# Two streams' tokens loaded apart, the last residual sum in column halves, and a new order of issue in a two-layer gated-attention kernel

## The chip, the cores and the metric

One program on one core of a Trainium2 chip. The time is the device time of one launch in microseconds (us); lower is better. TensorE (PE) does the matrix products and the transposes, VectorE (DVE) and ScalarE (ACT) read the products out of PSUM and do the elementwise work, GpSimd (Pool) works on SBUF alone here, and SyncE (SP) issues the DMAs.

## The reference

Four streams (batch 4) of 256 tokens, 128 features, and a context of the same size. Two layers of gated residual blocks; each block is added with a factor tanh(g):

```
x = x + tanh(gx[0]) * slot_attention(layernorm(x), ctx)   # 3 iterations
x = x + tanh(gf[0]) * top2_linear_experts(layernorm(x))   # 8 experts
x = x + tanh(gx[1]) * cross_attention(layernorm(x), ctx)  # 16 equal heads
x = x + tanh(gf[1]) * top2_gelu_experts(layernorm(x))     # 8 experts, 512 wide
```

```
def slot_attention(slots, P):
    k, v = rmsnorm(P) @ Wk.T, rmsnorm(P) @ Wv.T
    for _ in range(3):
        q = rmsnorm(slots) @ Wq.T
        attn = softmax(einsum('bkd,bmd->bkm', q, k) * SCALE, axis=-2)
        attn = attn / (sum(attn, axis=-1) + 1e-6)
        slots = gru_cell(attn @ v, slots)
    return slots
```

The top-2 experts of the last block compute, for every token, all eight experts `gelu(x @ W1[e] + b1[e]) @ W2[e] + b2[e]` and weigh them with gates that are zero outside the two largest.

## The kernel before

The 1024 tokens lie as 8 tiles of 128, two to a stream; half h is four tiles, so half 0 holds streams 0 and 1. Every engine has a list of calls in the order in which it issues them, written out by hand at the end of its block: `hidden(s, i)` is stream s in iteration i of the slot attention, `up(n)` and `down(n)` are the two products of unit n of the last block. The engines meet only through semaphores; each stage of a stream waits for the call of another engine that feeds it, so an order that puts a call too early stops its engine until the input is there, and everything behind it on that engine.

The stages of one iteration are, on PE: `hidden` (recurrent gates), `rstd_rows` (the scale of each slot, from Pool's power, made into rows), `scores`, `state_gates`, `updates`, `update_columns`, `update_gates`, `candidate`. ACT does the exponentials, sigmoids and tanh, DVE the scaling, the low parts of split numbers and the GRU sums. Products that need it are made of three passes of a high and a low part (`h`, `l`). Iterations of four streams are interleaved, then the linear experts of streams 0 and 1, and their cross attention.

The last block has 64 units n = 32 h + 4 e + c (half h, expert e, quarter c of the 512 hidden columns). `up(n)` is three passes of 128x512 on PE, `gelu(n)` is two activations on ACT (`hh` rounded, and the full value into the buffer `c_tok`), `gelu_low(n)` on DVE is their difference `hl`, and `down(n)` adds three passes into the bank of the expert. PE issues `up(n)` and then `down(n-2)`. After the fourth unit of an expert k = 8 h + e, `gate_output(k)` on DVE multiplies the bank with the gates of this expert, which are in DRAM and are loaded, spread over the partitions, into one of four buffers `wbc` (256 KB each). The first half's units run while streams 2 and 3 still go through their linear experts and cross attention.

SP's queue at the end of its block: it stores the gates of half 0, loads the gates of experts 0 to 7, stores those of half 1, loads k = 8 to 11, then `store_half(0)`, which waits for DVE's `store_sum(0)` (output of the first half), then the loads of k = 12 to 15, then the two stores of the second half. `load_gates(k)` waits for `gate_output(k-4)`.

At the start PE runs warm-up products on a blank tile (`warm_up(9)`, two passes each), then transposes the context, forms `mq` (the product of the two slot weights, scaled by DVE L806), and transposes the two GRU weights (`whh`, `wih`). The layer norm statistics of x are formed by DVE per half (`first_stats(h)`), and Pool takes their powers (`first_rstd(h)`, `first_slot_rstd(h)`).

Names in the rows: `PS` is PSUM, `tok` the normalised tokens, `xh`/`xl` high and low parts of the columns, `rst` the scale of the slots, `late` the sum of the experts' outputs, `pn_tok` (late in the program) the output. L1197 is the transpose, L1202 to L1204 `up`, L1497 `down`, L1288 `hidden`, L721 the load of the gelu table, L1073 `gelu_low`, L1088 `gate_output`, L1097 `add_output`, L1112 `add_sum`, L1120 and L1127 `store_sum`.

## Time and profile before

| | us |
|---|---|
| median of 3 runs | 213.15 (213.02 to 213.46) |
| profiled execution, whole | 213.29 |
| its span | 211.4 |
| PE busy | 201.4 (95%) |
| ACT busy | 168.0 (79%) |
| DVE busy | 165.9 (78%) |
| Pool busy | 93.9 (44%) |

The span is the time from the first to the last instruction of the profiled execution; what is outside it is launch and end. A busy share is an average over the program: an engine at 78% may be full in one stretch and wait in another. So the table only ranks the engines; the stretches below tell which one ends last where.

### The profile page before, as it was taken

What the parts mean: (1) busy time and instruction counts of PE and PEld (TensorE: products, weight loads), DVE (VectorE), ACT (ScalarE), POOL (GpSimd) and SP (SyncE); (2) the same over time, 40 slices, a digit from 0 to 9 for tenths busy, and PEclk for the clock granted to TensorE, in tenths of its full rate; (3) what the DMA queues carried; (4) which work ended last, traced back from release to release, by engine and by line L of the source; (5) the groups of instructions that cost most, each with busy time, mean ns of one, the idle gap of its engine ahead of it and who ended that gap; (6) DMA issues with size and microseconds to landing.
All of it is one profiled execution on the core that took longest, in us unless ns stands there. A gap on an engine that the chain in (4) does not pass through costs nothing.

```text
span 211.4 us, 3700 instructions
## 1 busy us (share of the span) xinstructions
PE 201.4 (95%) x1101; PEld 167.2 (79%) x1101; DVE 165.9 (78%) x545; ACT 168.0 (79%) x406; POOL 93.9 (44%) x140
## 2 busy tenths in 40 slices
PE   8999999999999988969999999969999999999993
PEld 8687888998999767857888888758877888888882
DVE  2657867988899998789698998837878768776874
ACT  3697996887874878788658999898988788999990
POOL 4655899989995783110035853971230300000000
PEclk9999999999999999999999999999999999999999
DMA  4786420132240000000005200300000422410001
GB/s 129 200 188 197 113 74 0 54 93 82 78 139 10 2 0 5 0 0 3 0 31 194 83 0 0 99 0 3 0 0 0 131 71 79 125 48 2 0 3 50
DMA packets 15353, 12.07 MB, mean 57 GB/s; under 512 B 1694, under 2 KB 12246, under 8 KB 15334
## 3 DMA queue, kind: packets, MB, share of 16 engines
q1 hardware_dynamic: 15334, 11.84, 19.2%
q8 instruction: 9, 0.15, 0.3%
q14 instruction: 10, 0.08, 0.1%
HBM read 11.28 MB, written 0.56 MB: 56 GB/s over the span
## 4 chain that ended last, share of the span: by engine, by line
PE 80%; DVE 9%; ACT 6%; issue 3%; ACTq 0%; DVEq 0%
PE PS L1497 19%; PE PS L1202 9%; PE PS L1204 8%; PE PS L1203 8%; PE PS L1328 5%; PE PS L1303 4%; PE PS L1197 4%; PE PS L1288 2%; PE PS L1320 2%; PE PS L1321 2%; PE PS L1209 2%; PE PS L1440 2%; PE PS L1338 2%; PE PS L1340 1%; PE PS L1339 1%
## 5 line engine op out<-in xcount | busy, mean ns | idle before, releaser
L1073 DVE TENSOR_TENSOR hl<-c_tok,hh 128x512 fp32r<-128x512 f32 x63 | 44.8, 713 | 16.5 <-ACT c_tok L732 15.6
L729 ACT ACTIVATE hh<-PS,vec 128x512 fp32r<-128x512 f32 x63 | 43.6, 692 | 10.5 <-PE PS L1204 6.3
L732 ACT ACTIVATE c_tok<-PS,vec 128x512 f32<-128x512 f32 x63 | 43.3, 688 | 0.0
L1202 PE MATMUL PS<-xh,w1h 128*128 128x512 f32 x64 | 26.0, 407 | 2.5 <-ACT c_tok L732 1.8
L498 POOL TENSOR_TENSOR rs<-ve,neg_half 128x2 f32<-128x2 f32 x12 | 10.3, 859 | 36.4 <-DVE ve L949 36.2
L1204 PE MATMUL PS<-xh,w1l 128*128 128x512 f32 x64 | 25.2, 394 | 0.0
L1203 PE MATMUL PS<-xl,w1h 128*128 128x512 f32 x64 | 25.1, 393 | 0.0
L1497 PE MATMUL PS<-hh,w2h 128*128 128x512 f32 x60 | 24.6, 410 | 0.0
L1497 PE MATMUL PS<-hh,w2l 128*128 128x512 f32 x60 | 23.9, 398 | 0.0
L1497 PE MATMUL PS<-hl,w2h 128*128 128x512 f32 x60 | 23.7, 394 | 0.0
L1202 PEld LDWEIGHTS PS<-xh,w1h 128*128 128x128 f32 x64 | 12.0, 188 | 5.4 <-ACT c_tok L732 2.0
L538 POOL TENSOR_TENSOR late<-late 128x512 f32<-128x512 f32 x6 | 8.9, 1477 | 13.1 <-DVE late L1088 12.8
L1204 PEld LDWEIGHTS PS<-xh,w1l 128*128 128x128 f32 x64 | 12.0, 188 | 2.8
L1203 PEld LDWEIGHTS PS<-xl,w1h 128*128 128x128 f32 x64 | 12.1, 189 | 2.5
L1328 PE MATMUL PS<-pv,E 128*128 128x129 f32 x96 | 13.5, 283 | 0.0
L1497 PEld LDWEIGHTS PS<-hh,w2h 128*128 128x128 f32 x60 | 11.3, 188 | 2.7 <-DVE hl L1073 0.4
L1497 PEld LDWEIGHTS PS<-hh,w2l 128*128 128x128 f32 x60 | 11.2, 187 | 2.6
L1497 PEld LDWEIGHTS PS<-hl,w2h 128*128 128x128 f32 x60 | 11.3, 189 | 2.2
L1338 PE MATMUL PS<-xh,gxwh 128*128 128x256 f32 x36 | 12.4, 344 | 0.6 <-DVE xl L899 0.6
L877 DVE CUSTOM_DVE_ANT_0 E<-PS,zz,crs 128x256 f32<-128x256 f32 x24 | 10.6, 480 | 2.6 <-PE PS L1303 2.4
L1328 PEld LDWEIGHTS PS<-pv,E 128*128 128x128 f32 x96 | 11.8, 191 | 1.0 <-ACT pv L637 0.6
L628 ACT ACTIVATE E<-E,neg_max 128x256 f32<-128x256 f32 x24 | 11.9, 499 | 0.7 <-DVE neg_max L881 0.5
(261 smaller groups left out, 550.8 us busy)
## 6 DMA issues: line engine op xcount, KB each, us to landing
wbc<-gates_dram SPq DMA_DIRECT2D x16, 256.0 KB, 3.5
w1r<-in_L_ffn_W SPq DMA_DIRECT2D x8, 256.0 KB, 2.7
w2r<-in_L_ffn_W SPq DMA_DIRECT2D x8, 256.0 KB, 2.8
x_tok<-in_x SPq DMA_DIRECT2D x2, 256.0 KB, 3.4
c_tok<-in_ctx SPq DMA_DIRECT2D x2, 256.0 KB, 3.7
late<-in_L_xattn_Wo SPq DMA_DIRECT2D x1, 512.0 KB, 6.0
wbc<-in_L_ffn_We SPq DMA_DIRECT2D x1, 512.0 KB, 6.1
out_x<-pn_tok SPq DMA_DIRECT2D x1, 256.0 KB, 3.9
```

Source lines behind the costliest of these rows:

```text
L498: pool.tensor_tensor(rs[:, k, tiles(s)], ve[:, k, tiles(s)], neg_half[:, 0:MT], ALU.pow).then_inc(pool_done[s], 1)
L628: last = act.activation(E[:, t, :], E[:, t, :], ACT.Exp, bias=neg_max[:, t:t + 1], accum_out=row_sum[:, t:t + 1])
L729: act.activation(hh[n % NH][:, :], up_bank(n), ACT.Gelu, bias=b)
L732: act.activation(hx[n % 2], up_bank(n), ACT.Gelu, bias=b).then_inc(gelu_ready, 1)
L877: last = dve.tensor_tensor_reduce(E[:, t, :], SC(s)[:, m * S:(m + 1) * S], rst_rows[:, cols(s)], crs[:, t:t + 1], LOWEST, ALU.mult, ALU.ma ...
L1073: dve.tensor_tensor(hl[n % NH][:, :], hx[n % 2], hh[n % NH][:, :].bitcast(f32), ALU.subtract).then_inc(hl_ready, 1)
L1202: pe.matmul(bank, xhi, whi, start=True, stop=False)
L1203: pe.matmul(bank, xhi, wlo, start=False, stop=False)
L1204: return pe.matmul(bank, xlo, whi, start=False, stop=True)
L1328: last = pe.matmul(SC(s)[:, kt * (D + 1):(kt + 1) * (D + 1)], E[:, t, kt * P:(kt + 1) * P], pv[:, t, :], start=(m == 0), stop=(m == MT - 1))
L1338: pe.matmul(bank, gxwh[:, w], xh[:, cols(s)], start=start, stop=False)
L1497: last = pe.matmul(down_bank(k), w[:, e, c, :], x[n % NH][:, :], start=start, stop=stop)
```

## The change

The tokens of half 0 are loaded in two DMAs of 128 KB, one to a stream, where it was one of 256 KB. `first_stats`, `first_rstd` and `first_slot_rstd` take a part p = 0, 1, 2 (stream 0, stream 1, half 1) instead of a half; their operations on part 0 and 1 have two columns instead of four. One warm-up of two passes goes (9 to 8); the single one after `mq` now stands in `slot_query_keys`. `add_sum(1)` on DVE becomes `add_sum_half(0)` and `add_sum_half(1)`. The rest moves calls in the lists of all four compute engines.

```diff
-        ld_x, ld_c = [sem("ld_x0"), sem("ld_x1")], [sem("ld_c0"), sem("ld_c1")]
+        ld_x, ld_c = [sem("ld_x0"), sem("ld_x1"), sem("ld_x2")], [sem("ld_c0"), sem("ld_c1")]
...
-        WARM = 9
+        WARM = 8
...
+        def part(s):
+            return min(s, 2)
+
+        def part_tiles(p):
+            return half_tiles(1) if p == 2 else tiles(p)
...
-                sp.dma_start(x_tok[:, half_tiles(h), :], x_v[:, half_tiles(h), :]).then_inc(ld_x[h], 16)
+                for p in ((2,) if h else (0, 1)):
+                    sp.dma_start(x_tok[:, part_tiles(p), :], x_v[:, part_tiles(p), :]).then_inc(ld_x[p], 16)
...
-            def first_stats(h):
-                dve.wait_ge(ld_x[h], 16)
-                for t in range(HT * h, HT * h + HT):
+            def first_stats(p):
+                each = range(part_tiles(p).start, part_tiles(p).stop)
+                dve.wait_ge(ld_x[p], 16)
+                for t in each:
                     last = dve.bn_stats(st[:, 0, t, :], x_tok[:, t, :])
...
+            def add_sum_half(c):
+                t2 = slice(HT + MT * c, HT + MT * c + MT)
+                dve.wait_ge(oT_ps[1], 1)
+                dve.tensor_tensor(x_tok[:, t2, :], tiled(PS[:, 4, half(c)]), x_tok[:, t2, :], ALU.add).then_inc(x_added[1], 1)
...
-                    dve.wait_ge(x_added[h], 1)
+                    dve.wait_ge(x_added[h], c + 1)
...
-            context_columns(0); vec_a_(); slot_query_keys(); warm_up(1); state_transposes(); input_transposes(); slot_keys(0)
+            context_columns(0); vec_a_(); slot_query_keys(); slot_keys(0); state_transposes(); first_columns(0)
...
-            gate_output(8); gelu_low(41); gate_output(9); store_sum(0); gelu_low(42); gelu_low(43); add_output(9)
+            gate_output(8); gelu_low(41); add_sum(0); gate_output(9); gelu_low(42); add_output(9)
...
-            gate_output(11); gelu_low(50); add_output(11)
+            gate_output(11); gelu_low(50); store_sum(0); gelu_low(51); add_output(11); gelu_low(52); gelu_low(53)
...
-            gelu_low(62); gelu_low_half(0); gelu_low_half(1); add_sum(1); last_output(0); last_output(1)
-            store_sum(0, 1); store_sum(1, 1)
+            add_output(14); gelu_low(62); gelu_low_half(0); add_sum_half(0); gelu_low_half(1)
+            last_output(0); last_output(1); add_sum_half(1); store_sum(0, 1); store_sum(1, 1)
```

Other moves: `norm_columns(0,3)` on PE goes before the update gates of stream 3; on DVE `row_inverse(3,3)` goes before `scale_updates(2,3)`, and `row_inverse(1,1)` before `scale_updates(0,1)`; streams 3 and 2 change places in the linear experts; on ACT `normalise(3,2)` goes before `gelu(17)`; on Pool `we0_low` and `fold_wo` are issued later.

PE at the start, behind the context transposes and the product for `mq`. `ident,whh` and `ident,wih` are the transposes of the GRU weights, `ctxT,mq` is slot_keys(0), `ident,tok` are the first columns of a stream, `wihT,wv0` the value gates, `slots,whhT` hidden(s, 1). Before:

```order
L1209 MATMUL PS<-blank 128x128
L1197 MATMUL PS<-ident,whh 128x128 [waits mq_ready,ld_whh]
L1197 MATMUL PS<-ident,whh 128x128 x2
L1197 MATMUL PS<-ident,wih 128x128 [waits vecA_ready,ld_wih]
L1197 MATMUL PS<-ident,wih 128x128 x2
L1246 MATMUL PS<-ctxT,mq 128x512 [waits ctxT_ready,mq_ready]
L1197 MATMUL PS<-ident,tok 128x128 [waits dve_done0]
L1197 MATMUL PS<-ident,tok 128x128
L1197 MATMUL PS<-ident,tok 128x128 [waits dve_done1]
L1197 MATMUL PS<-ident,tok 128x128
L1233 MATMUL PS<-wihT,wv0 128x384 [waits ctxT_ready,ld_wv0,wihT_ready]
L1288 MATMUL PS<-slots,whhT 128x256 [waits act_done0,whhT_ready]
```

and after:

```order
L1221 MATMUL PS<-blank 128x128
L1259 MATMUL PS<-ctxT,mq 128x512 [waits ctxT_ready,mq_ready]
L1209 MATMUL PS<-ident,whh 128x128 [waits mq_ready,ld_whh]
L1209 MATMUL PS<-ident,whh 128x128 x2
L1209 MATMUL PS<-ident,tok 128x128 [waits dve_done0]
L1209 MATMUL PS<-ident,tok 128x128
L1209 MATMUL PS<-ident,wih 128x128 [waits vecA_ready,ld_wih]
L1209 MATMUL PS<-ident,wih 128x128 x2
L1209 MATMUL PS<-ident,tok 128x128 [waits dve_done1]
L1209 MATMUL PS<-ident,tok 128x128
L1301 MATMUL PS<-slots,whhT 128x256 [waits act_done0,whhT_ready]
```

slot_keys(0) has moved to the front, and the value gates have left the stretch (they stand 15 rows below hidden(0,1)).

ACT before the first gelu. `pe_done2` and `pe_done3` release the stages of streams 2 and 3, `dve_done0` and `dve_done1` the two `normalise` calls (`tok<-x_tok`) whose columns feed unit 0. Before:

```order
L642 ACTIVATE xh<-PS 128x256 [waits pe_done2]
L711 ACTIVATE zz<-PS 128x2x256 [waits pe_done1]
L642 ACTIVATE xh<-PS 128x256 [waits pe_done3]
L673 ACTIVATE tok<-x_tok,nmr,rs 128x128 [waits dve_done0]
L646 ACTIVATE PS<-PS,b_gate 128x256 [waits pe_done2]
L721 ACT_TABLE_LOAD
L721 ACTIVATE gelu_col<-inv_d 128x1 [waits consts]
L673 ACTIVATE tok<-x_tok,nmr,rs 128x128 [waits dve_done1]
```

and after:

```order
L650 ACTIVATE xh<-PS 128x256 [waits pe_done2]
L719 ACTIVATE zz<-PS 128x2x256 [waits pe_done1]
L729 ACT_TABLE_LOAD
L729 ACTIVATE gelu_col<-inv_d 128x1 [waits consts]
L681 ACTIVATE tok<-x_tok,nmr,rs 128x128 [waits dve_done0]
L654 ACTIVATE PS<-PS,b_gate 128x256 [waits pe_done2]
L650 ACTIVATE xh<-PS 128x256 [waits pe_done3]
L686 ACTIVATE xh<-PS 128x256 [waits pe_done0]
L681 ACTIVATE tok<-x_tok,nmr,rs 128x128 [waits dve_done1]
```

The table load and the small activation behind it have moved ahead of both `normalise` calls.

DVE in the last block's second half, from gate_output(11), which waits for `ld_gates3`. `hl<-c_tok,hh` is a gelu_low, `late<-PS,late` an add_output. Before:

```order
L1088 SCALAR_TENSOR_TENSOR PS<-PS,vec,wbc 128x512 [waits ld_gates3,h_used]
L1073 TENSOR_TENSOR hl2<-c_tok,hh2 128x512 [waits gelu_ready]
L1097 TENSOR_TENSOR late<-PS,late 128x512 [waits y2_added,y1_gated]
L1073 TENSOR_TENSOR hl3<-c_tok,hh3 128x512 [waits gelu_ready]
L1073 TENSOR_TENSOR hl0<-c_tok,hh0 128x512 [waits gelu_ready]
L1073 TENSOR_TENSOR hl1<-c_tok,hh1 128x512 [waits gelu_ready]
L1088 SCALAR_TENSOR_TENSOR PS<-PS,vec,wbc 128x512 [waits ld_gates0,h_used]
L1073 TENSOR_TENSOR hl2<-c_tok,hh2 128x512 [waits gelu_ready]
```

and after:

```order
L1097 SCALAR_TENSOR_TENSOR PS<-PS,vec,wbc 128x512 [waits ld_gates3,h_used]
L1082 TENSOR_TENSOR hl2<-c_tok,hh2 128x512 [waits gelu_ready]
L1134 TENSOR_TENSOR pn_tok<-PS,x_tok 128x512 [waits x_added0,lT_ps0]
L1082 TENSOR_TENSOR hl3<-c_tok,hh3 128x512 [waits gelu_ready]
L1106 TENSOR_TENSOR late<-PS,late 128x512 [waits y2_added,y1_gated]
L1082 TENSOR_TENSOR hl0<-c_tok,hh0 128x512 [waits gelu_ready]
L1082 TENSOR_TENSOR hl1<-c_tok,hh1 128x512 [waits gelu_ready]
L1097 SCALAR_TENSOR_TENSOR PS<-PS,vec,wbc 128x512 [waits ld_gates0,h_used]
L1082 TENSOR_TENSOR hl2<-c_tok,hh2 128x512 [waits gelu_ready]
```

`pn_tok<-PS,x_tok` is store_sum(0), which has moved down to this place; before, it stood on DVE twelve rows above gate_output(11), right behind gate_output(9). The add_output behind gate_output(11) is one gelu_low later.

## Rows read from the trace of the kernel before

**Rows 1.** The page's busy time of each engine.

```profile
PE 201.4 (95%) x1101; PEld 167.2 (79%) x1101; DVE 165.9 (78%) x545; ACT 168.0 (79%) x406; POOL 93.9 (44%) x140
```

**Rows 2.** Stretches: length, busy and count of each engine, clock, DMA share, GB/s.

```profile
30.00:61.00 31.00, 30.94 (x211) 28.11 (x209) 25.74 (x103) 24.68 (x79) 29.42 (x36) 1.00 0.24 73
...
57.40:82.30 24.90, 23.34 (x146) 19.88 (x145) 23.91 (x104) 17.68 (x57) 19.04 (x35) 1.00 0.12 38
...
82.30:95.20 12.90, 11.10 (x80) 9.41 (x78) 10.19 (x43) 10.60 (x33) 1.44 (x3) 1.00 0.00 1
...
142.00:204.00 62.00, 62.00 (x290) 50.08 (x290) 47.26 (x98) 54.21 (x91) 5.48 (x4) 1.00 0.14 39
```

**Rows 3.** Timeline to 11 us: start, length, instruction, [idle before, releaser].

```profile
1.04 4.21 PE L1209 MATMUL PS<-blank 128*128 128x128 f32 x18 [1.04 <-DVE blank L797]
...
1.22 0.49 SPq L339 DMA_DIRECT2D c_tok<-in_ctx  x1
...
4.77 0.31 ACT L587 ACTIVATE E<-c_tok 128x128 f32<-128x128 f32 x1 [2.76 <-DMA c_tok<-in_ctx]
...
7.05 0.35 DVE L806 TENSOR_SCALAR mq<-PS,vec_a 128x128 f32<-128x128 f32 x1 [0.47 <-PE PS L1217]
...
7.55 0.52 PE L1197 MATMUL PS<-ident,whh 128*128 128x128 f32 x3 [0.39 <-DVE mq L806]
...
9.51 0.66 ACT L609 ACTIVATE slots<-PS 128x256 f32<-128x256 f32 x2 [0.53 <-PE PS L1197]
...
9.53 0.81 PE L1233 MATMUL PS<-wihT,wv 128*128 128x384 f32 x2
...
10.06 0.69 ACT L581 ACTIVATE kqT<-PS,vec_a 128x512 f32<-128x512 f32 x1
...
10.18 0.59 PE L1288 MATMUL PS<-slots,whhT 128*128 128x256 f32 x2
```

**Rows 4.** Timeline, 90.3 to 95.3 us.

```profile
90.52 0.39 ACT L642 ACTIVATE xh<-PS 128x256 fp32r<-128x256 f32 x1 [1.83 <-PE PS L1197]
...
91.69 1.28 ACT L721 ACT_TABLE_LOAD   x1
...
94.28 0.74 DVE L978 TENSOR_TENSOR xl<-PS,xh 128x256 fp32r<-128x256 f32 x2
...
95.17 0.47 PE L1202 MATMUL PS<-xh,w1h 128*128 128x512 f32 x1 [0.75 <-DVE xl L978]
```

**Rows 5.** Timeline, at 141.7 us.

```profile
141.72 0.50 PE L1202 MATMUL PS<-xh,w1h 128*128 128x512 f32 x1 [1.76 <-ACT c_tok L732]
```

**Rows 6.** Timeline of SP at 177, of DVE and PE from 188 to 195.

```profile
176.77 0.39 SPq L388 DMA_DIRECT2D out_x<-pn_tok  x1
...
177.20 2.26 SPq L383 DMA_DIRECT2D wbc<-gates_dram  x2
...
188.38 0.68 DVE L1097 TENSOR_TENSOR late<-PS,late 128x512 f32<-128x512 f32 x1
...
192.56 0.75 DVE L1088 SCALAR_TENSOR_TENSOR PS<-PS,vec,wbc 128x512 f32<-128x512 f32 x1
...
193.34 0.69 DVE L1073 TENSOR_TENSOR hl<-c_tok,hh 128x512 fp32r<-128x512 f32 x1
...
194.63 0.39 PE L1497 MATMUL PS<-hh,w2h 128*128 128x512 f32 x1
```

**Rows 7.** DMA issues: us to landing; the load issued at 177.20, that at 187.76.

```profile
wbc<-gates_dram SPq DMA_DIRECT2D x1, 256.0 KB, 4.0
...
wbc<-gates_dram SPq DMA_DIRECT2D x1, 256.0 KB, 3.1
```

**Rows 8.** Timeline of DVE, from 206 us.

```profile
206.54 0.68 DVE L1112 TENSOR_TENSOR x_tok<-PS,x_tok 128x512 f32<-128x512 f32 x1
...
207.14 0.87 DVE L1107 SCALAR_TENSOR_TENSOR late<-PS,vec,wbc 128x256 f32<-128x256 f32 x2
...
208.21 0.82 DVE L1127 TENSOR_TENSOR pn_tok<-PS,x_tok 128x256 f32<-128x256 f32 x2 [0.20 <-PE PS L1197]
```

More of the change, by code:

```diff
@@ L768, in _ @@
-            update_gate(2, 3); candidate(2, 3); update_gate(3, 3); candidate(3, 3)
-            for n in range(0, 4):
+            context_squares(0); context_columns(0); slot_keys(0); state_weights(); first_slots(0); first_slots(1)
+            hidden(0, 1); rstd_rows(0, 1); hidden(1, 1); rstd_rows(1, 1); context_squares(1); input_weights()
+            exps(0, 1); vectors(); slot_values(0, 1); context_columns(1); exps(1, 1); value_gates(); slot_values(1, 1)
+            slot_keys(1); update_columns(0, 1); first_slots(2); attn_weights(); gates(); reset_gate(0, 1)
@@ new lines, in _ @@
+            normalise_odd(1, 2); scale_scores(3, 3); attn_max(1); row_inverse(3, 3); scale_updates(2, 3)
+            add_attention(0); norm_stats(0, 3); update_low(2, 3); scale_updates(3, 3); norm_offset(0, 3)
+            add_attention(1); norm_stats(1, 3); normalise_odd(0, 3); update_low(3, 3); reset_state(2, 3)
+            norm_offset(1, 3); normalise_odd(1, 3); candidate(2, 3); norm_low(0, 3); reset_state(3, 3); norm_low(1, 3)
+            candidate(3, 3); keep_slots(2, 3); new_part(2, 3); keep_slots(3, 3); new_slots(2, 3); router_bias(0)
@@ L1168, in _ @@
             gate_output(3); gelu_low(17); attn_max(2); attn_max(3); gelu_low(18); gelu_low(19); gate_output(4)
-            for n in range(20, 23):
-                gelu_low(n)
-            add_attention(3); norm_stats(3, 3); gelu_low(23); add_attention(2); norm_offset(3, 3); gelu_low(24)
-            norm_stats(2, 3); gelu_low(25); norm_offset(2, 3); normalise_odd(3, 3); normalise_odd(2, 3); gelu_low(26)
-            gate_output(5); gelu_low(27); norm_low(3, 3); norm_low(2, 3); gelu_low(28); gelu_low(29); router_bias(1)
@@ new lines, in _ @@
+            add_attention(3); norm_stats(3, 3); gelu_low(25); norm_offset(2, 3); norm_offset(3, 3)
+            normalise_odd(3, 3); gelu_low(26); normalise_odd(2, 3); gate_output(5); gelu_low(27); norm_low(2, 3)
+            norm_low(3, 3); gelu_low(28); gelu_low(29); router_bias(1); gelu_low(30); router_top(1); gelu_low(31)
+            router_gates(1); gelu_low(32); gelu_low(33); gate_columns(1); gate_output(6); gelu_low(34); gelu_low(35)
+            gate_output(7)
+            for n in range(36, 41):
+                gelu_low(n)
@@ new lines, in _ @@
+            candidate(1, 3); norm_columns(0, 1); state_gates(3, 2); updates(3, 2); route_logits(0); slot_tokens(1)
+            attn_keys(1); update_columns(3, 2); update_gates(2, 2); candidate(2, 2); attn_values(1)
+            norm_columns(1, 1); experts(0, 0, 0); experts(0, 0, 1); update_gates(3, 2); route_logits(1)
+            experts(0, 1, 0); experts(0, 1, 1); experts(1, 0, 0); candidate(3, 2); hidden(2, 3); mean_squares(2, 3)
+            experts(1, 0, 1); experts(1, 1, 0); experts(1, 1, 1); rstd_rows(2, 3); scores(2, 3); state_gates(2, 3)
```

264 lines of the change are left out of this document (123 added, 141 removed).

## The prediction

> **What bounds the kernel now.** I read the page's busy times first, then the stretches, then the rows of the stretches in which TensorE is not full. TensorE (PE) is busy 201.4 us of 211.4, the next engines 168.0 and 165.9 [rows 1]. What the change can win lies in the 10 us in which PE is idle and in the work that stands behind them. The stretches [rows 2] say where: from 30 to 61 us PE is idle for 0.06 us, and over the 62 us of the last feed-forward part for nothing. Reordering can win nothing there and only lose. From 57.4 to 82.3 VectorE (DVE) is busy 23.91 of 24.90 us and PE 23.34: this stretch is bound by DVE, whose instructions the change leaves as they are. From 82.3 to 95.2 neither is full (PE 11.10, DVE 10.19, ACT 10.60 of 12.90): a chain of latencies that ends when the first unit of the feed-forward part starts. The other idle time is at the start (PE waits for data), around 140 us (ACT's two table loads), and in the last 5 us.
>
> I make the sum against the profiled execution, 213.29 us (span 211.4 and about 1.9 around it); the median of the runs is 213.15, so 0.14 is taken off at the end.
>
> **1. The start.** The change adds one DMA issue (0.49 us for the context load's own [rows 3]) ahead of the context load, which reached ACT at 4.77. The two half loads carry the same bytes as the one did, so I let the context land between 0 and 0.45 us later. The bound below is 0 since nothing is taken away ahead of it. Two of the 18 warm-up passes go (4.21/18 = 0.23 each), so PE is free at about 4.8 instead of 5.25 and starts on the context up to 0.3 later than before. That delay then meets the 0.39 us that PE idles before the `whh` transposes, waiting for `mq` (7.05, 0.35), which hangs on the product of two small weights and not on x [rows 3]. What PE does next is new: slot_keys(0) comes straight after `mq`, and the value gates (9.53 to 10.18, so 0.65 of PE's time) come later. ACT must read slot_keys(0) (0.69) before it copies the transposed weights. I count: keys 7.55 to 8.42, ACT 8.6 to 9.2, ACT's weight copies and first slots (0.66 for two) to about 9.96, hidden(0) on PE at 10.06, against 10.18 before [rows 3]. But at 10.18 PE had 0.65 us of value gates done that are now still to do, so PE's work is some 0.5 behind. The earlier power for streams 0 and 1 does not help: the statistics of x were ready before ACT had its slots. Behind it, row_inverse(1) stands ahead of scale_updates(0) on DVE, so update_columns(0) waits once for about 0.36.
> Set against this, Pool is busy 29.42 of 31.00 us from 30 to 61 [rows 2], and where PE waits a moment for one of Pool's powers, an earlier PE would have waited longer: a part of a debt vanishes there, and Pool's order is eased (the low parts of a weight go to later). I keep **+0.2** at 57 us. Bounds: +0.5 (nothing absorbed), −0.2 (the head gains its 0.12 and Pool's waits go too).
>
> **2. 57 to 82 us.** DVE has the same instructions in a slightly different order and is 96% full (23.91/24.90 [rows 2]). **0**, but the debt of +0.2 is carried through. Bounds ±0.3, the size of a single wait that DVE has left (0.99 us idle in all).
>
> **3. The handover to the feed-forward part (82 to 95 us).** ACT's table load of 1.28 us (91.69) stood between two links of the chain. Behind it come a small activation and normalise(1,3), whose transposes on PE feed ACT's xh and DVE's xl (94.28, 0.74 for two), which releases unit 0 at 95.17 after 0.75 idle [rows 4]. ACT had been idle 1.83 us before 90.52 [rows 4]; the change puts the table load there (right after weight_columns(1)), where it costs nothing as long as it is issued before 89.2. It goes, but what is late next is DVE: its xl for stream 1, the candidates and norm_low all fall into the same 3 us, and DVE's scale_updates(2,3) has become later by 0.12 (row_inverse(3,3) stands ahead of it now). PE's gates of stream 3 are also asked for before norm_columns(1,3). Following the links by their durations, xl of norm_low(1) ends at 94.65 to 94.75 instead of 95.02, and unit 0 starts at 94.75 to 94.85: **−0.4**. Bounds: 0 (DVE takes all of it) and −0.9, half of the 1.80 us that PE idles in this stretch.
>
> **4. The feed-forward part up to 142.** The stream order is exchanged (3 before 2 in places) and normalise(3,2) goes before gelu(17) on ACT. PE has one long wait there, 1.76 us up to 141.72 for ACT [rows 5], where ACT loads two tables and does the attention's exponentials; normalise(3,2) is still released by DVE's normalise_odd behind a gate product, so the wait stays. **+0.05**, bounds −0.3 and +0.3.
>
> **5. The gate loads.** This is the step that the diff does not show at first sight. The store of the first half waits for store_sum(0). On SP's queue the gate loads of experts 12 to 15 stand behind that store. Before, DVE finished store_sum(0) at about 176.7, SP issued the store at 176.77 and load 12 at 177.20, and it landed 4.0 us later at 181.2, 11 us before its user: gate_output(12) at 192.56 [rows 6, 7]. After the change store_sum(0) takes the place that a 0.68 us sum has at 188.38, so it ends at 189.06. The store goes out at 189.1 and load 12 at 189.5. With the 4.0 us of its own row it lands at 193.5. DVE's order puts gate_output(12) ahead of gelu_low(54). The gate product starts at 193.6 instead of 192.56 (1.0 late), takes 0.75, then gelu_low(54) takes 0.69 (before at 193.34), and PE's down(54), which stood at 194.63 behind a gelu_low that ended at 194.03, now starts at about 195.0. **+0.4**: of the lateness of 1.0 us the slack of 0.6 is gone first. Bounds: 0 if load 12 lands as load 15 did (3.1 us, at 192.6), and +0.9 if it takes half a us more than the 4.0. I take 4.0 since in that row, too, the store of the half stood just ahead of it and another load behind.
> [...] The two rows of equal size, 3.1 and 4.0 us, do not fit one fixed price, and I go by the rows.
>
> **6. The tail.** add_sum(1) (0.68 us at 206.54) becomes two halves of about 0.41 (the row of two 128x256 sums reads 0.82). The first stands between the two last gelu_low halves, where DVE waits a moment for ACT, and delays gelu_low_half(1) by an estimated 0.1; then last_output starts when PE's last pass is done, 207.14 before, about 207.2 now. The second lies beside PE's last transposes, which start once last_output (0.87 for two) is half done, but must end before the store sums at 208.21 [rows 8]. **+0.08**, bounds −0.1 and +0.15.
>
> **Sum:** 0.2 + 0 − 0.4 + 0.05 + 0.4 + 0.08 = +0.33; 213.29 + 0.33 − 0.14 = **213.5 us**.
>
> **The rivals.**
> A. The forecast, with sizes off by a few tenths: 213.2 to 213.8.
> B. The gate load lands in time (3.1 to 3.5 us after its issue) and the rest is as forecast: −0.1, 213.1. For it: load 15 took 3.1. Against: it needs 3.0 us to cost nothing at DVE and 3.6 to cost nothing at PE, and load 12 took 4.0.
> C. Faster: load 12 in time, and the handover gives −0.9 because every freed wait on ACT reaches PE. −0.9 + 0.05 + 0.08, with a start debt that the stalls absorb, is −0.8: 212.4. For it: PE idles 1.80 us in that stretch, and ACT's 1.28 us load stood before the last link [rows 2, 4]. Against: DVE is busy 10.19 of 12.90 there, and the last links are DVE's.
> D. Slower by the gate load alone: the loads 13 to 15, which before were spread over 11 us, now queue behind it at once. If load 12 takes 5.0 us, gate_output(12) starts at 194.6, PE's down(54) at 196.0: +1.35 instead of +0.4, 214.4. It decides from a landing over 3.6 us after the issue (192.56 + 0.6 − 189.5), and costs a us for each us. For it: 4.0 with only one load behind, against 3.1 for one with nothing behind it or before it [rows 7]. Against: what is queued later should not hold up what is queued first.
> E. TensorE's clock. The granted clock reads 1.00 in all stretches, yet the warm-up passes of 128 columns come 0.23 us apart, those of the `whh` group (0.52 for three) at a shorter pitch: PE changes from its lower level (1.2 GHz) to the upper (2.4 GHz) early on, after warm-ups without a gap. With two passes fewer and the context later, PE idles up to 0.5 us at 4.6 to 5.1. If the rise comes 3 us later for it, that stretch of full PE work runs at half the rate: +1.5, 214.7 with what the waits there hide. Nothing in the rows excludes it. The Trainium skill, TensorE: Matmul & The Clock Gate, Part 1, says that the chip starts throttled, activity releases it, and the number of slow passes varies from run to run. That would also let a rise stay where it is.
>
> **How the numbers follow.** A .38, B .12, C .28, D .12, E .10. C is the only one that wins clearly, and its chance is this large since steps 1 to 3 rest on links followed through three engines, where an error of 0.5 us either way is easy. A change of under 0.2% (0.43 us) can't be told from none: the band is 212.7 to 213.6. A gives .20 within, .16 above and .02 below it; B .10 within and .02 below; C .24 below and .04 within; D and E lie above. Faster .28, same .34, slower .38. The range from 212.0 to 214.8 holds the centres of all cases; C's lower end and the upper parts of D and E are left out, about 2 in 10. The likeliest case's own range is 213.2 to 213.8.
>
> **What would show it.** Step 1: hidden(0) on PE at about 10.1 and the third transposition group of streams at the same time within 0.3; the first `whh` pass, if E holds, at the pitch of the warm-ups. Step 3: no table load between 91 and 93 us, and unit 0 starting 0.2 earlier than 95.17 in all (the debt of 0.2 and the gain of 0.4). Step 5: gate_output(12) on DVE with an idle time before it that the gate load ends, about 0.9 us, and a PE wait of 0.4 us before down(54), which is the only wait in the 62 us. Step 6: end of the last sum about 0.1 later behind the last pass of PE. The prediction is wrong if unit 0 starts earlier than 94.5 (C), if no wait stands before down(54) (B), or if PE shows a wait over 0.2 us anywhere else from 142 to 204 us.

## The result: 217.3 us, 4.2 slower, and the profile after

The changed kernel takes 217.32 us (median of 4 runs, 216.7 to 217.4), the kernel before in the same runs 213.09 (212.86 to 213.46). The ratio is 1.019, with a 95% interval of 1.0169 to 1.021. I had forecast 213.5 with a range from 212.0 to 214.8: the sign of the likeliest case was right, the size and the range were wrong. The profiled execution of the changed kernel took 216.7, span 214.6.

The page's busy times and the waits of TensorE over the whole program (total, times, longest) answer to [rows 1]:

```profile
PE 202.2 (94%) x1099; PEld 165.5 (77%) x1099; DVE 171.0 (80%) x548; ACT 168.4 (78%) x406; POOL 96.3 (45%) x144
...
PE PS L1214 <- ACT c_tok L740: 1.5, 1, 1.5
PE PS L1394 <- issue: 1.3, 1, 1.3
...
PE PS L1510 <- DVE hl L1082: 0.6, 1, 0.6
```

PE does the same work. DVE, whose instructions hardly changed, is busy 5 us longer: some of its instructions take longer (`out_bias` 1.8 in all, the gelu_lows 1.0, `dl<-m` 0.7), and that is the first trace of the cause. PE's waits have new rows, L1394 (`attn_values`) and L1510 (`down`) among them. To find where the 3.2 us of span were lost I compared the start on PE of each call that both kernels have:

```
                        before   after   difference
hidden(0,2)              23.98   23.89     -0.1
updates(2,2)             57.37   57.13     -0.24
attn_values(0)           60.58   61.69     +1.1  (its place in the order is also later)
scores(2,3)              76.78   78.92     +2.1
up(0)                    95.17   96.94     +1.8
up(17)                  129.38  131.66     +2.3
up(50)                  185.58  188.02     +2.4
down(54)                194.63  197.85     +3.2
up(63)                  203.70  207.00     +3.3
last transposes         208.15  211.27     +3.1
```

The start is no loss in this pair of executions, which is chance: at updates(2,2) the nine profiled executions with the old start lie 0 to 0.6 us ahead of 57.37 (median 0.4), and the one in this table is the latest of them; the eight with the new start and no other delay ahead of this point lie between 0.24 ahead and 0.33 behind (median 0). So the new start is about 0.4 later. The stretch from 57 to 82 us, which I had priced at nothing, loses 2.3; the handover gives 0.3 back; the last block up to 131 us loses 0.5, and down(54) 0.9.

The stretches of the changed kernel (columns as in [rows 2]):

```profile
57.40:82.30 24.90, 21.87 (x135) 18.06 (x133) 23.87 (x96) 15.65 (x51) 16.18 (x30) 1.00 0.08 23
82.30:95.20 12.90, 11.72 (x81) 10.05 (x81) 10.50 (x48) 10.88 (x34) 2.81 (x4) 1.00 0.01 2
...
142.00:204.00 62.00, 59.92 (x279) 47.69 (x277) 45.64 (x95) 53.47 (x89) 8.92 (x7) 1.00 0.13 39
```

In the first row DVE is as full as before (23.87) but gets through 96 instructions where it had done 104. The busy share shows a full engine in both kernels; the count shows that it got less done. The timeline of DVE, Pool and PE at 59 us shows why:

```profile
59.13 2.38 POOL L467 TENSOR_TENSOR we0l<-wbc,we0h 128x1024 fp32r<-128x1024 f32 x1
59.17 0.29 DVE L975 TENSOR_TENSOR bias_row<-PS,bo_bc 128x128 f32<-128x128 f32 x1
59.49 2.10 DVE L976 TENSOR_SCALAR out_bias<-bias_row,tg 128x128 f32<-128x128 f32 x1
61.51 0.47 DVE L950 BATCH_NORM_STATS2 st<-x_tok 128x6 f32<-128x128 f32 x2
...
59.78 0.60 PE L1386 MATMUL PS<-ctxT,wkq 128*128 128x256 f32 x2
61.69 0.68 PE L1394 MATMUL PS<-wvo,ctxT 128*128 128x128 f32 x4 [1.31 <-issue]
```

DVE's L976 multiplies a 128x128 tile from SBUF into SBUF. In the kernel before it took 0.29 us; here it takes 2.10 and ends at 61.59, just as Pool's `we0_low` (59.13 + 2.38 = 61.51) is through. PE's `attn_values(0)` waits for it. No semaphore joins the DVE and the Pool instruction; the trace calls DVE busy.

There is a second such place. Pool's `split_down(6)` (`w2h`, `w2l`) now stands between `route_weights(3)` and `route_gates(3)`, and beside it DVE's `dl<-m`, two elements a partition, takes 0.78 us where it took 0.18 in the run tail (below):

```profile
115.02 1.62 POOL L490 TENSOR_TENSOR w2l<-w2r,w2h 128x512 fp32r<-128x512 f32 x1
...
115.88 0.78 DVE L997 TENSOR_TENSOR dl<-m 128x2 f32<-128x2 f32 x1
```

The gate load, as forecast in its mechanism. Timelines of SP, DVE and PE and the DMA issue (to be read against [rows 6, 7]):

```profile
191.53 0.39 SPq L396 DMA_DIRECT2D out_x<-pn_tok  x1
191.96 1.96 SPq L391 DMA_DIRECT2D wbc<-gates_dram  x4
...
wbc<-gates_dram SPq DMA_DIRECT2D x1, 256.0 KB, 4.4
...
196.45 0.76 DVE L1097 SCALAR_TENSOR_TENSOR PS<-PS,vec,wbc 128x512 f32<-128x512 f32 x1 [1.37 <-DMA wbc<-gates_dram]
...
197.85 0.50 PE L1510 MATMUL PS<-hh,w2h 128*128 128x512 f32 x1 [0.62 <-DVE hl L1082]
```

### The profile page after: what moved, and what is told of

It is laid out like the page before. It is cut to its first block, busy times and chain, and to the rows that moved or that the text cites. A ratio compares the mean times of both kernels' runs of the same rounds, so it can differ in the third digit from the quotient of the medians.

```text
span 214.6 us, 3704 instructions
## 1 busy us (share of the span) xinstructions
PE 202.2 (94%) x1099; PEld 165.5 (77%) x1099; DVE 171.0 (80%) x548; ACT 168.4 (78%) x406; POOL 96.3 (45%) x144
## 4 chain that ended last, share of the span: by engine, by line
PE 65%; DVE 15%; ACT 8%; issue 6%; DMA 4%; POOL 1%; SPq 1%; DVEq 0%; ACTq 0%; POOLq 0%
PE PS L1510 15%; PE PS L1214 7%; PE PS L1216 7%; PE PS L1215 7%; PE PS L1316 4%; PE PS L1341 4%; PE PS L1209 3%; PE PS L1301 2%; DMA wbc<-gates_dram 2%; PE PS L1333 2%; PE PS L1334 2%; PE PS L1351 2%; DMA c_tok<-in_ctx 1%; ACT c_tok L740 1%; DVE st L950 1%
## 5 line engine op out<-in xcount | busy, mean ns | idle before, releaser
L1082 DVE TENSOR_TENSOR hl<-c_tok,hh 128x512 fp32r<-128x512 f32 x63 | 45.8, 729 | 13.8 <-ACT c_tok L740 13.1
L1510 PE MATMUL PS<-hh,w2h 128*128 128x512 f32 x60 | 25.4, 424 | 0.7 <-DVE hl L1082 0.6
L1510 PE MATMUL PS<-hh,w2l 128*128 128x512 f32 x60 | 23.8, 396 | 0.0
L1510 PE MATMUL PS<-hl,w2h 128*128 128x512 f32 x60 | 23.6, 394 | 0.0
L1510 PEld LDWEIGHTS PS<-hh,w2h 128*128 128x128 f32 x60 | 11.3, 188 | 4.7 <-DVE hl L1082 2.8
L1510 PEld LDWEIGHTS PS<-hh,w2l 128*128 128x128 f32 x60 | 11.3, 188 | 2.6
L1510 PEld LDWEIGHTS PS<-hl,w2h 128*128 128x128 f32 x60 | 11.3, 189 | 1.8
L1316 PE MATMUL PS<-slots,kqT 128*128 128x256 f32 x48 | 12.2, 381 | 0.0
```

Source lines behind the costliest of these rows:

```text
L1082: dve.tensor_tensor(hl[n % NH][:, :], hx[n % 2], hh[n % NH][:, :].bitcast(f32), ALU.subtract).then_inc(hl_ready, 1)
L1316: last = pe.matmul(SC(s)[:, m * S:(m + 1) * S], kqT[:, t * P:(t + 1) * P], slots[:, cols(s)], start=True, stop=True)
L1510: last = pe.matmul(down_bank(k), w[:, e, c, :], x[n % NH][:, :], start=start, stop=stop)
```

## The experiments

All times are medians; the kernel before, measured beside each of them, took 213.0 to 213.1. Two theories stood against each other. P: Pool's long operation holds DVE's SBUF-to-SBUF operations. O: the new order of PE and DVE from 57 to 82 us is itself worse. A third, G, is the gate load of step 5.

**a_psum**, the hold taken away on DVE's side, no instruction moved:

```diff
-                link(dve.tensor_tensor(bias_row[:, :], GB(0)[:, D:2 * D], bo_bc[:, :], ALU.add))
-                dve.tensor_scalar(out_bias[:, :], bias_row[:, :], tg[:, 1:2], None, ALU.mult).then_inc(ob_ready, 1)
+                link(dve.tensor_tensor(GB(0)[:, D:2 * D], GB(0)[:, D:2 * D], bo_bc[:, :], ALU.add))
+                dve.tensor_scalar(out_bias[:, :], GB(0)[:, D:2 * D], tg[:, 1:2], None, ALU.mult).then_inc(ob_ready, 1)
```

> The changed kernel, in which DVE's bias row is kept in the PSUM bank it is read from (in place) instead of in SBUF; order and instruction counts stay. Theory P (DVE's SBUF-to-SBUF tensor_scalar L976 was held for the whole of Pool's we0_low, 2.10 us instead of 0.29): L976 is back at about 0.3 us, PE's 1.48 us stall before attn_values(0) goes, and the time falls by 1.5 to 1.8 us against the changed kernel, to about 215.6. Theory O (the new order of DVE and PE between 57 and 82 us is what costs): L976 may get short, but PE waits elsewhere for the same calls, and the time stays at 217.0 to 217.4.

Measured 216.6 (216.1 to 217.8). Its DVE and Pool timeline:

```profile
60.08 0.35 DVE L972 TENSOR_SCALAR out_bias<-PS,tg 128x128 f32<-128x128 f32 x1
60.35 0.47 DVE L946 BATCH_NORM_STATS2 st<-x_tok 128x6 f32<-128x128 f32 x2
60.86 0.25 DVE L950 BATCH_NORM_AGGREGATE mv<-st 128x2 f32<-128x6 f32 x2
61.14 0.99 DVE L954 TENSOR_SCALAR ve<-mv 128x2 f32<-128x2 f32 x1
...
59.70 2.41 POOL L467 TENSOR_TENSOR we0l<-wbc,we0h 128x1024 fp32r<-128x1024 f32 x1
```

Reading from PSUM, the multiplication runs beside the same Pool operation in 0.35 us. The two kinds behind it, `BATCH_NORM_STATS2` and `BATCH_NORM_AGGREGATE`, have SBUF on both sides too and are not held. But `ve<-mv`, a tensor_scalar from SBUF into SBUF with two elements a partition, is: 0.99 instead of 0.17, until Pool is through at 62.1. The mechanism is P's; the gain was about half of what I expected. In the trace the stretch from 57 to 82 us costs 1.4 instead of 2.3, since the hold passed on to the next operation that can be held.

**a_pool**, the hold taken away on Pool's side, by moving `we0_low()` up:

```diff
-            we0_high(); slot_rstd(2, 2); split_down(3); split_up(4); slot_rstd(3, 2); split_down(4); split_up(5)
-            split_down(5); we0_low(); norm_rstd(0, 1)
+            we0_high(); slot_rstd(2, 2); we0_low(); split_down(3); split_up(4); slot_rstd(3, 2); split_down(4); split_up(5)
+            split_down(5); norm_rstd(0, 1)
```

> The changed kernel with Pool's we0_low moved up, to directly behind slot_rstd(2,2) (about 48.5 us), so that near 59.5 us Pool runs split_down(5), whose two operations are 0.6 and 1.3 us long. Theory P (a two-port DVE operation waits for the end of the Pool operation that runs when it starts): out_bias takes at most 0.6 to 0.9 us instead of 2.10, no other DVE operation is held for 1 us (in a_psum the hold of 0.8 went over to the next such operation), and the time is 1.2 to 1.8 us below the changed kernel, about 215.7. Rival O: 217.

Measured 218.6 (216.6 to 219.3; two runs at 216.6 and 217.0, four from 218.5 up): a miss. out_bias fell to 0.74 us as expected, but `slot_rstd(3,2)` stood behind the 2.4 us and its power came later, at 55.19:

```profile
53.96 1.27 POOL L483 TENSOR_TENSOR w1l<-w1r,w1h 128x512 fp32r<-128x512 f32 x1
55.19 0.69 POOL L502 TENSOR_TENSOR rst<-mse,neg_half 128x2 f32<-128x2 f32 x1
```

PE's rstd_rows(3,2) started at 55.94, where it had started at 54.52. Pool is too full here (29.42 of 31.00 us [rows 2]) to take 2.4 us more ahead of a power.

**a_later**, `we0_low()` moved down to where Pool idled:

```diff
-            split_down(5); we0_low(); norm_rstd(0, 1); route_scale(0); split_up(6)
+            split_down(5); norm_rstd(0, 1); route_scale(0); we0_low(); split_up(6)
```

> The changed kernel with Pool's we0_low moved down instead of up: behind norm_rstd(0,1) and route_scale(0), where Pool idled up to 2.2 us before route_weights(0) and DVE has no SBUF-to-SBUF operation in a row that PE waits for at once. Theory P: out_bias on DVE takes 0.3 us, slot_rstd(3,2) is not delayed as it was in a_pool, and the time is 1.0 to 1.8 us below the changed kernel, 215.5 to 216.3. If another DVE operation is held by it between 62 and 66 us: 216.8 to 217.4. Rival O: 217.3.

Measured 215.88 (215.6 to 217.0), 1.4 below the changed kernel. Its DVE and Pool timeline:

```profile
59.89 0.28 DVE L972 TENSOR_SCALAR out_bias<-bias_row,tg 128x128 f32<-128x128 f32 x1
...
62.28 2.38 POOL L467 TENSOR_TENSOR we0l<-wbc,we0h 128x1024 fp32r<-128x1024 f32 x1
```

Same DVE instruction, same operands, same order on DVE, PE and ACT: 0.28 instead of 2.10, by a move on Pool alone.

**b_hold and b_hold2**, the hold put into the kernel before, at two places:

```diff
-            slot_rstd(1, 2); we0_low(); fold_wo()
-            split_up(5); split_down(5); split_up(6)
+            slot_rstd(1, 2); fold_wo()
+            split_up(5); split_down(5); we0_low(); split_up(6)     # b_hold
+            split_up(5); we0_low(); split_down(5); split_up(6)     # b_hold2
```

> The kernel before with only Pool's we0_low moved down to directly ahead of split_up(6), so that it starts at 58.8 to 59.6 us, just ahead of DVE's out_bias at 59.74. Theory P: out_bias or the SBUF-to-SBUF operation next to it takes 1.3 to 2.3 us instead of 0.29 and the kernel is 1.0 to 1.8 us slower, 214.1 to 214.9. Rival (in this order DVE has slack there, or the hold belongs to the changed order): 213.0 to 213.3.

> The kernel before with only Pool's we0_low moved down to directly ahead of split_down(5), where in b_hold's trace Pool came free at 59.31 us; DVE's out_bias tensor_scalar starts at 59.70 there. Theory P: it takes about 2.1 us instead of 0.3 (until we0_low is through at 61.8), PE waits before attn_values(0), and the kernel is 1.2 to 1.8 us slower than before, 214.4 to 214.9 (some of it, up to 0.3, from we0_low being late for PE's experts, as in b_hold). Rival: no more than b_hold's 213.7.

b_hold took 213.72: Pool reached `we0_low` only at 61.23, when out_bias had run in 0.30; it missed its moment there, and the time lies between the two expectations. The 0.6 us have two sources, both from Pool's list that is now later. Pool's power for `td` ended 2.5 us later and ACT waited 0.70 for it, which made PE's norm_columns(1,1) 0.4 late. And another DVE instruction was held, 0.88 us where the kernel before has 0.16, which made update_gates(3,2) 0.63 late:

```profile
64.84 0.88 DVE L985 TENSOR_TENSOR dl<-m 128x2 f32<-128x2 f32 x1
...
64.43 1.27 POOL L475 TENSOR_TENSOR w1l<-w1r,w1h 128x512 fp32r<-128x512 f32 x1
```

b_hold2 took 214.46, ratio 1.0068 (1.0054 to 1.0081):

```profile
58.94 2.40 POOL L459 TENSOR_TENSOR we0l<-wbc,we0h 128x1024 fp32r<-128x1024 f32 x1
...
59.34 2.08 DVE L964 TENSOR_SCALAR out_bias<-bias_row,tg 128x128 f32<-128x128 f32 x1
```

The hold is back, in the other kernel, with the same 2.1 us; the time is 1.4 higher. In this trace PE is 0.40 ahead of the kernel before up to 57 us, starts attn_values(0) 0.94 behind it and stays 1.1 behind to the end.

**a_store, b_late**, the gate load. a_store puts the store back in the changed kernel:

```diff
-            gate_output(9); gelu_low(42)
+            gate_output(9); store_sum(0); gelu_low(42)
...
-            gelu_low(50); store_sum(0); gelu_low(51)
+            gelu_low(50); gelu_low(51)
```

and b_late makes it late in the kernel before:

```diff
-            gate_output(9); store_sum(0); gelu_low(42)
+            gate_output(9); gelu_low(42)
...
-            gelu_low(50); add_output(11); gelu_low(51)
+            gelu_low(50); store_sum(0); gelu_low(51); add_output(11)
```

> The changed kernel with store_sum(0) moved back to directly behind gate_output(9). Theory G (the gate loads queued behind the late store cost): gate_output(12) on DVE no longer waits 1.37 us for its load, PE's stall of 0.9 us before down(54) goes, time 0.9 us less than the changed kernel, about 216.4. Rival: DVE work moved ahead delays a gelu_low at 177 us and gives the gain back, 217.3.

> The kernel before with store_sum(0) moved to behind gelu_low(50) and nothing else (add_output(11) one gelu_low later, as in the changed kernel). Theory G: load 12 is issued 0.4 us behind the store and takes 4.0 to 4.4 us, gate_output(12) waits 1.0 to 1.4 us and PE 0.4 to 0.9 before down(54): 213.5 to 213.9, against 213.1. Rival (the load lands in 3.1 to 3.5 when the loads behind it aren't in its way): 213.1.

a_store took 216.77. The wait at down(54) was gone, but at 178 us DVE had add_sum, gate_output and store_sum in a row ahead of gelu_low(42), and PE's down(42) waited 0.4 us for it and came 0.55 later than in the changed kernel. So about half of the gain was given back where the expectation's rival had put it. b_late took 214.31 (213.9 to 214.9), 1.3 over the kernel before, more than I had expected:

```profile
wbc<-gates_dram SPq DMA_DIRECT2D x1, 256.0 KB, 5.0
...
194.32 0.76 DVE L1085 SCALAR_TENSOR_TENSOR PS<-PS,vec,wbc 128x512 f32<-128x512 f32 x1 [1.95 <-DMA wbc<-gates_dram]
```

The load took 5.0 us here and 4.4 in the changed kernel, where it had taken 4.0 with one load behind it [rows 7]. Over all traces it took 4.4 to 5.0 with the store ahead and three loads behind (five kernels), 4.3 to 4.7 with two behind (four), and 3.7 to 4.3 with one (eleven).

**a_both and a_fix**, both mends in the changed kernel; on Pool as in a_later (a_both) or as in a_pool (a_fix), and on DVE:

```diff
-            gelu_low(50); store_sum(0); gelu_low(51)
+            gelu_low(50); gelu_low(51)
...
-            gelu_low(44); gelu_low(45)
+            gelu_low(44); store_sum(0); gelu_low(45)
```

> The changed kernel with we0_low behind route_scale(0) (a_later, 215.9) and store_sum(0) behind gelu_low(44). Theory: the two losses add: 0.9 to 1.1 below a_later, 214.8 to 215.0. Rival (they share a cover): 215.6 or more.

> The changed kernel with both mends: we0_low moved up as in a_pool, store_sum(0) behind gelu_low(44). Theory (the hold and the gate load are two separate losses that add): 1.5 plus 0.9 below the changed kernel, 214.6 to 215.0, and what is left over the kernel before (1.5 to 1.9) is the order from 57 to 131 us. Rival (they share a cover): 215.7, as a_pool alone.

a_both took 214.65 (214.3 to 216.2), 1.2 below a_later: the two losses add. a_fix took 216.27, outside both of its expectations; it has a_pool's late power in it.

**mid, mid_dve, a_mid**, the order from 57 to 95 us. mid is the kernel before with the changed order in this stretch, we0_low early and the bias row in PSUM; mid_dve has the changed order there on DVE alone; a_mid is a_both with the old order from 57 to 88 on all engines, Pool's split_down(6) at its old place among it. The first lines of DVE's list in mid:

```diff
-            add_slots(0); update_low(1, 3); norm_stats(0, 1); row_inverse(3, 2); out_bias_(); scale_updates(2, 2); reset_state(1, 3)
+            add_slots(0); update_low(1, 3); scale_updates(2, 2); row_inverse(3, 2); out_bias_(); norm_stats(0, 1); reset_state(1, 3)
```

> The kernel before, with the changed order only between 57 and 95 us on all engines (and the bias row in PSUM). Theory P: without Pool's hold the middle costs little: PE reached scores(2,3) about 0.5 us later than the hold explains, and the handover gives 0.3 back, so +0.2, 213.3. Theory O: the order itself costs 1.8 us or more, 214.9.

> The kernel before with only DVE's changed order from 57 to 95 us; PE, ACT and Pool as before. If DVE's order alone makes the 0.8 us that mid lost: 213.9. If it is PE's order (stages asked for too early) or that both have to fit: 213.0 to 213.4, or far more than 214 where DVE waits for products that PE still makes in the old order.

> The changed kernel with store_sum(0) behind gelu_low(44), the order of the kernel before from 57 to 88 us on all engines, and Pool as in head3; start, handover and last block are the changed ones. Theory: the middle's order is the rest of the loss, 0.8 us and more below a_both: 213.2 to 214.0. Rival (start and last block cost as much): 214.5.

mid took 214.0, ratio 1.0046 (1.0033 to 1.006): 1.0 us, between the two theories, so O is right in part. By its trace 0.9 of this is lost by scores(3,3) at 82 us; PE's waits there are 0.7 for ACT's `tok`, where it had 0.5, and 0.4 for `xc`, which it had not, with two short holds of DVE in the stretch (`ve<-mv` 0.54 instead of 0.29, `nmr<-mv,rs` 0.55 instead of 0.15 beside Pool's cast of split_down(6), which the mixing put there). The order alone is cheaper than that: in the traces of a_later and a_both, where out_bias is not held, PE loses 0.5 to 0.6 between updates(2,2) and scores(3,3). mid_dve took 217.4 (216.5 to 218.4): DVE's new order without PE's waits for products that PE makes in the old one. The two fit together and can't be judged apart. a_mid took 213.8 (213.4 to 216.2), 0.85 below a_both, as expected. But not all of it is won before 88 us: from up(0) to up(17) a_mid loses 0.1 and a_both 0.6, with the same calls of PE, ACT and DVE in that stretch. What differs there is Pool's split_down(6) and the hold of `dl<-m` beside it (0.61 us longer in a_both). This is read from traces; no run moves split_down(6) alone.

**head, head3, head2**, the changed start with the old order from 57 us on, with three orders of Pool. head has the changed one, head2 that of the kernel before, and head3:

```diff
-            slot_rstd(2, 2); split_down(3); split_up(4); slot_rstd(3, 2); split_down(4); split_up(5); split_down(5); we0_low()
+            slot_rstd(2, 2); we0_low(); split_down(3); slot_rstd(3, 2); split_up(4); split_down(4); split_up(5); split_down(5)
```

> The changed kernel's start (the split loads, eight warm-ups, its order on all engines up to 57 us) and from there the order of the kernel before, with the bias row in PSUM as in a_psum so that Pool's late we0_low can't hold DVE. The second half's residual sum stays in two halves. Theory: the start is worth -0.2 to -0.3 us of schedule at 57 us, so 212.8 to 212.9 against 213.1 of the kernel before; if TensorE's clock rises as late as it does in the kernel before, nothing or +0.2. Rival (the start was a loss that the one profile hid by an early clock): 213.5 or more.

> As head (changed start to 57 us, then the order before), with the bias row in SBUF as in the original, and Pool's we0_low behind slot_rstd(2,2) with split_up(4) put behind slot_rstd(3,2), so that neither a power is late nor DVE held for 2.4 us. Theory P: one group of runs, 213.0 to 213.5; the upper group of head (214.5 to 215.4) is gone. Rival (the groups have another cause in the start): two groups again.

> As head (changed start to 57 us, then the order before), but Pool has the order of the kernel before from its first center_tokens on, so we0_low is early. Theory P: in head, runs fell in two groups, 213.2 to 213.7 and 214.5 to 215.4, as DVE's operations started before or after Pool's 2.4 us we0_low; with it gone there is one group, 212.9 to 213.4. Rival (the groups come from the clock or the loads of the start): two groups here too.

head took 213.57, head3 213.51 (ratio 1.0037, 1.0018 to 1.0055): the start costs 0.4 us in the median. That misses my expectation for head. head3's profiled execution, one of its fastest, is level with the kernel before from 57 us (up(0) 0.04 earlier). Of twelve runs of head3, nine lie from 213.3 to 213.7 and three from 214.85 to 215.0, and head has four of twelve above 214.5; in a_mid it is five of twelve. With we0_low out of DVE's way in head3 the group is still there, so that hold isn't its cause, and no kernel with the old start has it (mid, tail, hand, hand_half, b_late, both b_hold; mid_dve's runs are spread too, but there the clock fell). What happens in those runs no profile caught; it stays open. head2 (216.9, far outside its expectation) showed something else. Pool's old order doesn't fit the new start, PE waited 1.4 us for a power at 48 us, and then its clock fell. The stretches of head2, with the granted clock as the third number from the right:

```profile
48.00:50.00 2.00, 0.56 (x4) 0.45 (x4) 0.91 (x3) 1.18 (x4) 1.86 (x3) 0.91 0.00 0
50.00:52.00 2.00, 2.00 (x10) 2.00 (x10) 0.05 (x1) 0.69 (x2) 1.89 (x3) 0.50 0.00 0
52.00:54.00 2.00, 2.00 (x10) 1.60 (x10) 1.26 (x6) 0.00 (x0) 1.95 (x4) 0.74 0.47 131
54.00:56.00 2.00, 2.00 (x16) 1.70 (x14) 1.72 (x8) 1.64 (x7) 1.08 (x3) 1.00 0.44 131
```

PE does 10 products in 2 us where it does 16 two us later, at a granted clock of 0.50, the lower of its two levels (1.2 GHz). The wait costs 1.6 us and the clock about as much again (against head PE was 0.2 late before the wait, 1.8 at rstd_rows(1,3) and 3.5 at hidden(3,2)). The other runs bear this out: two of head2 with a mean granted clock of 0.998 and 1.0 took 215.5 and 215.7, three with 0.988 or 0.989 took 216.9 to 217.0.

**tail**, the changed order from 95 us with `store_sum(0)` early:

> The kernel before up to 95 us, then the changed order on all engines, except that store_sum(0) stands behind gelu_low(44), so that the gate loads are early and DVE has no three sums in a row (in a_store PE waited 0.8 us for that). In the changed kernel PE lost 0.5 us from 96 to 131 us and 0.1 later. Theory: the order of the last block costs 0.5 to 0.7, 213.6 to 213.8. Rival (these losses came from stages that were late already when they were entered): 213.1.

Measured 213.4, ratio 1.0012 (1.0002 to 1.0022): 0.3 us, less than expected. Pool's split_down(6) kept its old place in tail, and from up(0) to up(17) it loses 0.1 where the changed kernel loses 0.5.

**hand, hand_half**, what was good in the change: the handover's order on PE, ACT and DVE (ACT's line is shown), and in hand_half also the last residual sum in halves:

```diff
-            weight_columns(1); update_columns(3, 3); normalise(0, 3); reset_gate(2, 3); load_gelu(); normalise(1, 3); reset_gate(3, 3)
+            weight_columns(1); load_gelu(); normalise(0, 3); reset_gate(2, 3); update_columns(3, 3); norm_high(0, 3); normalise(1, 3)
...
-            gelu_low_half(0); gelu_low_half(1); add_sum(1); last_output(0); last_output(1)
+            gelu_low_half(0); add_sum_half(0); gelu_low_half(1); last_output(0); last_output(1); add_sum_half(1)
```

> The kernel before with the changed order only in the handover (PE from attend(1), ACT from weight_columns(1), so with the gelu table load early, DVE from scale_scores(3,3), all up to the first unit); Pool as before. Theory: unit 0 starts 0.3 to 0.4 us earlier, 212.6 to 212.8. Rival (DVE's order eats what ACT gives): 213.0 to 213.2.

> The kernel before with the changed order in the handover (as hand, 212.95) and with the second half's residual sum in two halves at the end as in the changed kernel. In head3 PE's last transposes started 0.15 to 0.2 us earlier than in the kernel before with everything ahead of them equal. Theory: 0.1 to 0.2 below hand, 212.8 or less, and faster than both kernels. Rival (the gain is only in the last transposes and the stores end no earlier): 212.95.

hand took 212.95, ratio 0.9991 (0.998 to 1.0002), too little to tell from nothing, between the two expectations; in its trace PE's lead, 0.57 from the start on, grows to 0.81 at up(0), so the handover gave 0.25. hand_half took 212.66 (212.2 to 213.1), ratio 0.998 (0.997 to 0.9991): faster than both kernels. Its end on DVE:

```profile
204.99 0.42 DVE L1115 TENSOR_TENSOR x_tok<-PS,x_tok 128x256 f32<-128x256 f32 x1
205.38 0.42 DVE L1075 TENSOR_TENSOR hl<-c_tok,hh 128x256 fp32r<-128x256 f32 x1
205.97 1.04 DVE L1104 SCALAR_TENSOR_TENSOR late<-PS,vec,wbc 128x256 f32<-128x256 f32 x2 [0.17 <-PE PS L1502]
206.93 0.41 DVE L1115 TENSOR_TENSOR x_tok<-PS,x_tok 128x256 f32<-128x256 f32 x1
207.26 0.77 DVE L1129 TENSOR_TENSOR pn_tok<-PS,x_tok 128x256 f32<-128x256 f32 x2
```

The first half-sum fills the gap before the last gelu_low, last_output starts 0.17 us after PE's last pass of the first half ended, and the second half-sum lies under the transposes. In the kernel before, that pass ended at 206.75, but DVE had begun the whole sum (0.68) at 206.54, and last_output had to wait for it until 207.14 [rows 8]. In hand_half's trace the last store is issued 0.14 us earlier than in hand's for this.

## Why the prediction was wrong, step by step

The parts, from the changed kernel back to the kernel before: Pool's hold on out_bias 1.4 (a_later), the gate load 1.2 (a_both against a_later), the order from 57 to 88 us with split_down(6) 0.9 (a_mid against a_both), and 0.7 between a_mid and the kernel before. The first three and the last add up to 4.2 by construction. The last has a check of its own: start +0.4 (head3), last block's order +0.3 (tail) and the handover −0.1 (hand) give 0.6.

- Step 2 (57 to 82 us, "**0**", bounds ±0.3) is the step that failed. I saw DVE 96% full with the same instructions and took their durations as fixed. But a busy row is time held, not work done: one instruction grew by 1.8 us, and taking its hold away gave 1.4 us of the time back (a_later). The diff said that `we0_low` is issued later on Pool, and I wrote it down under the start as an easing. The step left out what on DVE runs beside a 2.4 us Pool operation that reads SBUF. The kernel before had signs of it. From its page and its timeline of DVE and Pool:

```profile
L1073 DVE TENSOR_TENSOR hl<-c_tok,hh 128x512 fp32r<-128x512 f32 x63 | 44.8, 713 | 16.5 <-ACT c_tok L732 15.6
...
132.38 1.32 POOL L538 TENSOR_TENSOR late<-late 128x512 f32<-128x512 f32 x1 [0.94 <-DVE late L1088]
...
133.13 1.11 DVE L1073 TENSOR_TENSOR hl<-c_tok,hh 128x512 fp32r<-128x512 f32 x1
```

A gelu_low with a mean of 713 ns takes 1.11 us where a Pool operation, begun first, ends 0.57 us into it. The Trainium skill, SBUF — State Buffer, "Who interferes with whom", says that a DVE instruction in a two-port mode, which a `tensor_scalar` can enter, and one with two inputs in SBUF contend with a GpSimd operation for a pair of ports, that whoever comes first keeps it for the whole instruction, and that one with at most one SBUF input outside these modes does not contend. The traces agree for out_bias and for gelu_low and `dl<-m`, which have two inputs in SBUF: out_bias took 0.35 us with its input in PSUM (a_psum), 0.28 with Pool's operation moved away (a_later) and 2.08 with it moved beside it (b_hold2). They do not show it beside Pool's power (below). The rest of the stretch's loss, 0.5 to 0.6 in the traces of a_later and a_both, was the reordered chain itself, which I had not followed call by call as I had the handover.
- Step 5 (gate load) was right in mechanism and place; its size, +0.4, was off. I took 4.0 us from the load's own row; it took 4.4 in the changed kernel's trace, which is the shortest of the five with this queue (5.0 the longest), and down(54) came 0.9 later in that trace. Over all runs it was 1.2, near rival D's price of 1.35 for a load of 5.0. The time to landing grew when four loads were issued in a row behind the store where it had been two, so D's argument held and my argument against it did not.
- Step 3 (handover): −0.4 forecast, −0.3 in the trace (2.04 late at scores(3,3), 1.77 at up(0)); hand shows 0.25 in the trace and 0.14 in the medians. Right in kind, below the forecast size.
- Step 1 (start): +0.2 forecast, +0.4 in head3's median and in the traces at 57 us, inside its bounds. hidden(0) started at 9.46 in the changed kernel's trace, not at 10.06, so the count by hand missed there. I had not allowed for two groups of runs.
- Step 4: +0.05 forecast; the trace shows 0.5 between up(0) and up(17). 0.1 of it is there in tail and a_mid too, the rest goes with Pool's split_down(6), which the step did not look at: the same kind of miss as in step 2. Tail shows 0.3 in all.
- Step 6: +0.08 forecast; wrong sign. I read 207.14 as the end of PE's last pass [rows 8]; last_output stood there behind the whole sum, 0.39 us after that pass. The first half-sum did not delay gelu_low_half(1) either (205.38 in hand_half, 205.42 in hand). The gain is 0.14 us in the trace and 0.3 in the medians (hand_half against hand), whose intervals overlap.
- Rival E (the clock): no. In the changed kernel's profile PE's passes of 128 columns went from 0.21 us apart to 0.11 after 4.3 us, in that of the kernel before between 5.7 and 6.6; in the other profiled executions it lies between 4.0 and 7.6, with either start. It varies from run to run with the same start, and so does the start's length, by up to 0.6 us among the nine traces with the old one.

## What to carry to other kernels

When a change moves a long operation of Pool, list what DVE runs in that time and look for tensor_tensor, tensor_scalar and scalar_tensor_tensor with all tensors in SBUF: here each was held to the end of Pool's instruction or beyond, even a two-element one. The busy share of the stretch doesn't show it; the instruction count does, and so does a DVE row that is longer than its like and ends with a row of Pool. Give such DVE operations a PSUM operand, or put Pool's long ones where DVE reads PSUM or PE isn't waiting. When a store is moved later, every load behind it in the queue moves too, and loads that are bunched took longer each here than when spread.
